# Dilated LSTMs: states kept in two more orders (even and odd apart, by position modulo twelve)

## What was changed

Two more copies of the states are kept. After p = 1 VectorE writes each graph's states with the even positions first and the odd ones behind, so the windows of two read 256 neighbours. The states for p = 3 and 4 lie in `h_dozens` by position modulo twelve, 12 rows of 44 (42 or 43 used, the rest zero): GpSimd copies the even positions there after p = 1, VectorE writes the odd ones after p = 2 and the results of p = 3. A window's step then reads whole rows, 352 columns in place of 340 for p = 3 and 264 in place of 256 for p = 4. The outputs are gathered in `h_out` in plain order, three quarters of them summed from both parts by GpSimd, the last quarter written by the last step of p = 4 on VectorE, which no longer splits it; TensorE turns them with one transpose in place of two matmuls. The unused recurrent weights of p = 1 go, and `ig`, `fc` and `tc` are put into buffers that are there already.

```diff
+TWELVE = 12
+RUN = 44
+PADDED = TWELVE * RUN
+FULL = N // TWELVE
+REST = N % TWELVE // 2
+WINDOWS = {2: N // 2, 3: PADDED // 3, 4: PADDED // 4}
...
-        steps += [(p, s, q, N // p, "igfo" if s else "igo") for s in range(p) for q in range(2)]
+        steps += [(p, s, q, WINDOWS[p], "igfo" if s else "igo") for s in range(p) for q in range(2)]
...
-def windows(tile, k):
-
-    p, s, q, w, _ = LSTM[k]
+def windows(h, dozens, k):
+    p, s, q, _, _ = LSTM[k]
     if p == 1:
-        return tile[:, q]
-    return tile[:, 2 * q:2 * q + 2, s:s + p * (w - 1) + 1:p]
-
-
-def flat(tile, k):
-
-    p, s, q, w, _ = LSTM[k]
+        return h[:, q]
+    if p == 2:
+        return h[:, 2 * q:2 * q + 2, s * WINDOWS[2]:(s + 1) * WINDOWS[2]]
+    return dozens[:, 2 * q:2 * q + 2, s::p]
+def in_windows(tile, k):
+    p, w = LSTM[k][0], LSTM[k][3]
     if p == 1:
-        return tile
-    return tile[:, 0:2 * w].rearrange("p (b w) -> p b w", b=2)
+        return tile[:, 0:w]
+    if p == 2:
+        return tile[:, 0:2 * w].rearrange("p (b w) -> p b w", b=2)
+    return tile[:, 0:2 * w].rearrange("p (b r a) -> p b r a", b=2, a=RUN)
...
-        whh_s = sb("d_whh_split", [P, 2, SKIPS, 4 * D], F32R)
+        whh_s = sb("d_whh_split", [P, 2, SKIPS - 1, 4 * D], F32R)
...
+        h_dozens = sb("d_h_dozens", [P, 2, GB, TWELVE, RUN], F32R)
+        h_out = sb("d_h_out", [P, GB, PADDED])
...
-        ig = sb("d_ig", [P, 2, N])
-        fc = sb("d_fc", [P, 2, N])
-        tc = sb("d_tc", [P, 2, N])
...
+            credit(pool, evens, joined)
+            pool.memset(f(h_dozens[:]), 0.0).then_inc(cleared, 1)
+            pool.wait_ge(cleared, 1)
...
+            def copy_evens(g, b):
+                wait_apart(pool, h2_lo, g, b)
+                src, dst = h_s[:, :, b, 0:WINDOWS[2]], h_dozens[:, :, b, 0::2]
+                pool.tensor_copy(dst[:, :, 0:REST, FULL], src[:, :, FULL * 6:])
+                pool.tensor_copy(dst[:, :, :, 0:FULL],
+                                 src[:, :, 0:FULL * 6].rearrange("p h (a r) -> p h r a", r=6)).then_inc(evens.sem, 1)
+            def join(g, b):
+                wait_apart(pool, h2_lo, g, THIRD + b // 2)
+                wait_apart(pool, turned, g, b - GB)
+                hi, lo = (f(h_dozens[:, h, b]).rearrange("p (u r) a -> p u r a", u=3)[:, :, 0:3] for h in range(2))
+                dst = h_out[:, b].rearrange("p (a u r) -> p u r a", u=3, r=4)[:, :, 0:3]
+                pool.tensor_tensor(dst, hi, lo, ALU.add).then_inc(joined.sem, 1)
+            def body(g, ahead):
+                for b in range(GB):
+                    copy_evens(g, b)
+                if ahead:
+                    split(pool, g, 1)
+                for b in range(GB):
+                    join(g, b)
+                roots(g)
             with pool.Fori(0, NG - 1) as g:
-                split(pool, g, 1)
-                roots(g)
-            roots(NG - 1)
+                body(g, True)
+            body(NG - 1, False)
...
+            def halves(src, k):
+                p, s, q, w, _ = LSTM[k]
+                if s < p - 1:
+                    return [(src[:, 0:columns(k)], lambda h: cell_s[:, k % 2, h, 0:columns(k)])]
+                if p == 1:
+                    return [(src.rearrange("p (w s) -> p s w", s=2),
+                             lambda h: h_s[:, h, q].rearrange("p (s w) -> p s w", s=2))]
+                if p == 2:
+                    both = src.rearrange("p (b w) -> p b w", b=2)
+                    odd = lambda h: h_dozens[:, h, 2 * q:2 * q + 2, 1::2]
+                    return [(both[:, :, FULL * 6:], lambda h: odd(h)[:, :, 0:REST, FULL]),
+                            (both[:, :, 0:FULL * 6].rearrange("p b (a r) -> p b r a", r=6),
+                             lambda h: odd(h)[:, :, :, 0:FULL])]
+                return [(in_windows(src, k), lambda h: h_dozens[:, h, 2 * q:2 * q + 2, s::p])]
             def output(g, k):
                 p, s, q, _, _ = LSTM[k]
                 w = columns(k)
-                gk, hk = gates[:, k % 2], h2[:, k % 2, 0:w]
-                hi, lo = ((flat(cell_s[:, k % 2, 0], k), flat(cell_s[:, k % 2, 1], k)) if s < p - 1 else
-                          (windows(h_s[:, 0], k), windows(h_s[:, 1], k)))
+                gk, hk = gates[:, k % 2], h2[:, k % 2]
                 wait(dve, gate_tanh, g, gate_number(k, "o"))
                 wait(dve, state_tanh, g, k)
-                dve.scalar_tensor_tensor(hk, gk[:, 3, 0:w], 1.0, tc[:, k % 2, 0:w], ALU.add, ALU.mult
+                if (p, s) == (SKIPS, SKIPS - 1):
+                    dst = h_out[:, 2 * q:2 * q + 2].rearrange("p b (a r) -> p b r a", r=TWELVE)[:, :, s::p]
+                    o, t = in_windows(gk[:, 3], k), in_windows(gk[:, 2], k)
+                    for b in range(2):
+                        last = dve.scalar_tensor_tensor(dst[:, b], o[:, b], 1.0, t[:, b], ALU.add, ALU.mult)
+                    last.then_inc(h2_done.sem, 1)
+                    return
+                dve.scalar_tensor_tensor(hk[:, 0:w], gk[:, 3, 0:w], 1.0, gk[:, 2, 0:w], ALU.add, ALU.mult
                                          ).then_inc(h2_done.sem, 1)
                 wait(dve, h2_done, g, k)
-                dve.tensor_copy(hi, flat(h2[:, k % 2], k)).then_inc(h2_hi.sem, 1)
+                for src, dst in halves(hk, k):
+                    last = dve.tensor_copy(dst(0), src)
+                last.then_inc(h2_hi.sem, 1)
                 wait(dve, h2_hi, g, k)
-                dve.tensor_tensor(lo, flat(h2[:, k % 2], k), f(hi), ALU.subtract).then_inc(h2_lo.sem, 1)
+                for src, dst in halves(hk, k):
+                    last = dve.tensor_tensor(dst(1), src, f(dst(0)), ALU.subtract)
+                last.then_inc(h2_lo.sem, 1)
...
+                        if p == 3:
+                            wait(pe, evens, g, 2 * q + 1)
...
-                        out = out if p == 1 else out.rearrange("p (b w) -> p b w", b=2)
+                        out = in_windows(out, k)
...
-                                        [windows(h_s[:, h], k) for h in range(2)], True, s == 0)
+                                        [windows(h_s[:, h], h_dozens[:, h], k) for h in range(2)], True, s == 0)
...
-                        wait(pe, h2_lo, g, K - 2 + b // 2)
+                        wait(pe, h2_done, g, K - 2 + b // 2)
+                    wait(pe, joined, g, b)
                     for c in range(C):
                         cols = slice(c * P, (c + 1) * P)
-                        for h in range(2):
-                            last = pe.matmul(ps[:, b, cols], h_s[:, h, b, cols], ident_r[:], start=h == 0, stop=h == 1)
+                        last = pe.transpose(ps[:, b, cols], h_out[:, b, cols], ident[:])
```

More of the change, by code:

```diff
@@ L634, in dilated @@
         wih_s = sb("d_wih_split", [P, 2, SKIPS, 4 * D], F32R)
-        whh_s = sb("d_whh_split", [P, 2, SKIPS, 4 * D], F32R)
+        whh_s = sb("d_whh_split", [P, 2, SKIPS - 1, 4 * D], F32R)
         gate_b = sb("d_gate_bias", [P, SKIPS, 4])
         ident = sb("d_ident", [P, P])
-        ident_r = sb("d_ident_r", [P, P], F32R)
         b_stack = sb("d_b_stack", [96, 2, D], F32R)
@@ L730, in dilated @@
             wih = tb("d_wih", [P, SKIPS, 4 * D])
-            whh = tb("d_whh", [P, SKIPS, 4 * D])
+            whh = tb("d_whh", [P, SKIPS - 1, 4 * D])
             bih = tb("d_bih", [P, SKIPS, 4])
@@ L754, in _ @@
                 sp.dma_start(wih[:], d["WihT"]).then_inc(w_in, 16)
-                sp.dma_start(whh[:], d["WhhT"]).then_inc(w_in, 16)
+                sp.dma_start(whh[:], d["WhhT"][:, 1:]).then_inc(w_in, 16)
             @block.gpsimd
@@ L789, in _ @@
                 dve.tensor_copy(wg_s[:, 0], wg[:])
-                dve.tensor_copy(ident_r[:], ident[:])
                 dve.tensor_tensor(gate_b[:], bih[:], bhh[:], ALU.add).then_inc(dve_lo, 1)
@@ L852, in dilated @@
         ig_done, fc_done = count("d_ig_done", LATER), count("d_fc_done", LATER)
-        state_done, state_tanh, h2_done, h2_hi, h2_lo = (
-            count("d_" + n, K) for n in ("state_done", "state_tanh", "h2_done", "h2_hi", "h2_lo"))
-        turned = count("d_turned", GB)
+        state_done, state_tanh, h2_done = (count("d_" + n, K) for n in ("state_done", "state_tanh", "h2_done"))
+        h2_hi, h2_lo = (count("d_" + n, K - 2) for n in ("h2_hi", "h2_lo"))
+        THIRD = next(k for k, t in enumerate(LSTM) if t[0] == 3 and t[1] == 2)
+        evens, joined, turned = (count("d_" + n, GB) for n in ("evens", "joined", "turned"))
+        cleared = sem("d_dozens_cleared")
         block = ctx.enter_context(nc.Block())
@@ L885, in state_tanhs @@
                 wait(act, state_done, g, k)
-                act.activation(tc[:, k % 2, 0:columns(k)], state[:, k % 2, 0:columns(k)], ACT.Tanh,
+                act.activation(gates[:, k % 2, GATE["g"], 0:columns(k)], state[:, k % 2, 0:columns(k)], ACT.Tanh,
                                scale=0.5).then_inc(state_tanh.sem, 1)
@@ L916, in _ @@
             norm.start_dve(dve)
```

(11 more changed lines are left out.)

## The program it belongs to

```python
def _lstm_last(Wih, Whh, bih, bhh, xs):      # xs [windows, p, 128]
    def step(carry, x_t):
        h, c = carry
        g = x_t @ Wih.T + h @ Whh.T + bias
        i, f, gg, o = jnp.split(g, 4, axis=-1)
        c = sigmoid(f) * c + sigmoid(i) * tanh(gg)
        h = sigmoid(o) * tanh(c)
...
for p in range(1, MAX_SKIP + 1):
    nw = Tv // p                             # Tv = 512
    wins = h[:, :nw * p, :].reshape(Bv * nw, p, Hd)
    last = _lstm_last(Wih[p - 1], Whh[p - 1], bih[p - 1], bhh[p - 1], wins)
    idx = jnp.arange(nw) * p + (p - 1)
    h = h.at[:, idx, :].set(last.reshape(Bv, nw, Hd))
```

## Where the time went without the edit

| | |
|---|---|
| time, median of 3 runs (lowest, highest) | 1568.3 us (1566.65, 1570.5) |
| the profiled execution: time, span | 1568.49 us, 1566.7 us |
| busy: TensorE, VectorE, ScalarE, GpSimd | 1395.0, 889.4, 589.4, 263.5 us |
| the window 460 to 940 us, most of the LSTMs: TensorE, VectorE, ScalarE | 463.99, 279.79, 215.57 us |

### Profiler output for the unedited kernel

The page is one execution under the profiler, slowest core; times in us unless marked ns, Lnnn a source line. Parts: engine busy times, 40 slices in busy tenths (PEclk is TensorE's granted clock), DMA queues, the critical chain, the costliest instruction groups (busy, mean ns, idle before and its releaser), DMA issues. The chain is left out here.

```text
span 1566.7 us, 22560 instructions
## 1 busy us (share of the span) xinstructions
PE 1395.0 (89%) x6528; PEld 1036.8 (66%) x6528; DVE 889.4 (57%) x2504; ACT 589.4 (38%) x1111; POOL 263.5 (17%) x317
## 2 busy tenths in 40 slices
PE   5799999995989989999999991977489999999997
PEld 3688888894857976885796681866345555555553
DVE  6713433433454575566457457449646667666764
ACT  2211112020254444435444441432145555555554
POOL 0044243313020030011001003315300101111111
PEclk9899999998799999999999995987679999999998
DMA  6001000002000000000000002000043332323320
GB/s 173 0 29 27 7 20 13 13 0 72 14 1 1 1 1 0 0 0 0 0 0 0 1 1 103 1 1 0 2 109 68 68 76 65 83 67 74 74 48 21
DMA packets 39348, 48.36 MB, mean 31 GB/s; under 512 B 5494, under 2 KB 23420, under 8 KB 39036
## 3 DMA queue, kind: packets, MB, share of 16 engines
q1 hardware_dynamic: 39292, 47.69, 12.1%
HBM read 18.31 MB, written 4.19 MB: 14 GB/s over the span
## 5 line engine op out<-in xcount | busy, mean ns | idle before, releaser
L1708 DVE CUSTOM_DVE_ANT_0 t_masked<-t_banks,t_mask 128x512 f32<-128x512 f32 x256 | 176.1, 689 | 117.1 <-PE t_banks L1788 114.3
L880 ACT ACTIVATE d_gates<-d_banks,d_gate_bias 128x256 f32<-128x256 f32 (+2 forms) x312 | 162.9, 566 | 108.6 <-PE d_banks L98 105.1
L1639 ACT ACTIVATE t_prob<-t_banks 128x512 f32<-128x512 f32 x256 | 153.5, 600 | 124.4 <-PE t_banks L1807 122.4
L96 PE MATMUL d_banks<-d_h_split,d_wih_split 128*128 128x256 f32 (+2 forms) x312 | 149.1, 478 | 14.4 <-DVE d_h_split L720 10.6
L97 PE MATMUL d_banks<-d_h_split,d_wih_split 128*128 128x256 f32 (+2 forms) x312 | 148.4, 476 | 0.0
L98 PE MATMUL d_banks<-d_h_split,d_wih_split 128*128 128x256 f32 (+2 forms) x312 | 148.2, 475 | 0.0
L1805 PE MATMUL t_banks<-t_stack 98*128 98x512 f32 x256 | 126.4, 494 | 0.9 <-ACT t_stack L1666 0.7
L1819 PE MATMUL t_banks<-t_prob,t_v 128*64 128x512 f32 x512 | 123.8, 605 | 0.0
L134 POOL TENSOR_SCALAR ln_var_eps<-ln_mean_var 128x4 f32<-128x4 f32 x48 | 12.7, 264 | 583.4 <-DVE ln_mean_var L126 583.4
L1788 PE MATMUL t_banks<-t_stack 96*128 96x512 f32 x256 | 105.3, 414 | 0.6 <-DVE t_low L1708 0.6
L1807 PE MATMUL t_banks<-t_mask_t,t_ident_r 128*128 128x512 f32 x256 | 101.3, 396 | 0.0
(11 more groups left out here) (340 smaller groups left out, 3254.3 us busy)
## 6 DMA issues: line engine op xcount, KB each, us to landing
t_stack<-t_qk SPq DMA_DIRECT2D x192, 128.0 KB, 2.4
x_all<-in_x SPq DMA_DIRECT2D x16, 256.0 KB, 4.4
xt<-in_xT SPq DMA_DIRECT2D x16, 256.0 KB, 2.6
out<-x_all SPq DMA_DIRECT2D x16, 256.0 KB, 2.3
s_adjt<-in_adjT SPq DMA_DIRECT2D x1, 1024.0 KB, 7.1
s_adj<-in_adj SPq DMA_DIRECT2D x1, 1024.0 KB, 9.4
d_at<-in_adjT SPq DMA_DIRECT2D x1, 1024.0 KB, 5.5
d_wih<-in_WihT SPq DMA_DIRECT2D x1, 1024.0 KB, 5.0
```

The lines of the kernel that those rows point to most:

```text
L96: pe.matmul(out, lhs[0], rhs[0], start=start, stop=False)
L880: act.activation(gates[:, k % 2, GATE[gate], 0:columns(k)], ps[:, n % RING, 0:columns(k)], ACT.Tanh, bias=gate_b[:, p - 1, GATE[gate]:GATE ...
L1639: act.activation(prob[:, m % 4, c], ps[:, T + t % 2], ACT.Exp, scale=-1.0).then_inc(exp_done.sem, 1)
L1708: dve.tensor_tensor_reduce(masked[:, t % 2], ps[:, S + t % 2], mask[:, c], 1.0, -BIG, ALU.add, ALU.min, low[:, m % 4, c:c + 1]).then_inc(m ...
```

## Expected

It took TensorE to bound the LSTM stage: gapless reads save 110 us, the steps' chain takes back 24, clearing costs 3, the shorter end saves 5, in sum -88 us. It predicted 1480 us, range 1455 to 1512.

## Measured

Change in run time: -4.3%.

The changed kernel takes 1500.53 us (median of four runs, 1499.37 to 1503.09) against 1568.03 us before on the same chip: ratio 0.957, 95% interval 0.9552 to 0.9588, 67.5 us less.

The account below looks back on a forecast made before the run.

Parts of the forecast that it names:

- the strided reads run at half the rate: LSTM matmuls against WihT: strided reads cost 0.88 ns a column, gapless ones 0.45; at 512 columns 0.45 against 0.23 us.
- TensorE's time is the stage's: LSTM stage: TensorE binds, busy 30.80 of 31, 26.00 of 26 and 35.00 of 35 us in three stretches of a group.
- 110 us for the reads with the padded widths: WihT matmuls of p=2, 3 and 4: gapless reads, less padding of WhhT products, save 27.6 us a group, 110 in four.
- 24 us that the steps' own chain of tanh and VectorE would take back: LSTM steps: a faster TensorE meets waits on tanh and VectorE, 6 us a group given back, 24 us.
- 3 us for clearing the padded copy: Clearing the padded copy of the states, done once: costs about 3 us.
- 5 us for the shorter end: End of each group: last output not split, half the turning matmuls; about 1.3 us a group, 5 us saved.
- GpSimd's copies and sums as a danger: GpSimd at some 8 us each: next split late, TensorE waits about 30 us a group, near 1580 us; slower 0.03.

## Afterwards

### Why the prediction was right, and where its sum was off

The main cause of the outcome, 1568.0 to 1500.5 us, is the gapless read. With only the reads made gapless the kernel before took 1472.1 us, 96.5 us less; with only the reads put back to every second, third or fourth state the changed kernel took 1585.5 us, 85 us more. In the traces a matmul of 512 columns starts 0.45 us after the one before with strided reads and 0.23 to 0.24 us without, and TensorE was the engine that bound the stage before: in its LSTM part (from the first matmul against WihT to the last that turns the outputs) it was busy for 486.6 of 505.2 us.

The readings below rest on that part in five kernels: before; with only the reads made gapless; the same with the padded widths; the whole change; and the whole change without GpSimd's large copies and sums (length; busy of PE, PEld, DVE, ACT, POOL; PEclk, DMA share, GB/s):

```profile
439.80:945.00 505.20, 486.64 (x2176) 378.09 (x2176) 299.26 (x671) 230.51 (x451) 37.46 (x48) 0.98 0.00 0
438.60:845.10 406.50, 372.81 (x2176) 329.21 (x2176) 296.45 (x671) 225.89 (x451) 37.53 (x48) 0.98 0.00 0
438.20:858.70 420.50, 387.26 (x2176) 341.73 (x2176) 298.94 (x671) 228.76 (x451) 37.47 (x48) 0.95 0.00 0
439.00:872.40 433.40, 385.01 (x2112) 338.38 (x2112) 320.32 (x668) 229.21 (x450) 88.09 (x96) 0.93 0.00 0
440.80:851.00 410.20, 379.77 (x2112) 332.75 (x2112) 303.22 (x668) 229.03 (x450) 56.35 (x81) 0.95 0.00 0
```

Point by point:

- That the strided reads run at half the rate, and that TensorE's time is the stage's: right. Three steps, 2, 3 and 4 elements, cost the same 0.9 ns a column, against 0.45 without gaps. The prediction read TensorE's full load from three stretches that it took for p = 2, 3 and 4; by the starts of the matmuls the third begins inside p = 3 (778 us, p = 4 starts at 786.8), which changes nothing, since TensorE is busy throughout.
- 110 us for the reads with the padded widths, less 24 us that the steps' own chain of tanh and VectorE would take back: right in size. Gapless reads with those widths and nothing else of the change gained 84.4 us (1568.0 to 1483.6), so 25.6 us were given back. By the rows above 14.7 of them are waits of TensorE (idle for 18.6 us before and 33.2 with the padded reads), most of them for VectorE's outputs, as the prediction said. The rest lies in TensorE's busy time, which fell by 99.4 us and not by 110 while the granted clock went from 0.98 to 0.95; the prediction has no clock in its sum, so the fit of 24 to 25.6 is in part luck.
- 3 us for clearing the padded copy and 5 us for the shorter end, together -2: a little small. From the padded reads alone to the whole change without GpSimd's large copies and sums the time falls by 6.3 us (1483.6 to 1477.3); the end of a group shortens from 21.4 to 18.9 us in the traces, and no run takes these edits apart. VectorE waits for the clearing, but the LSTMs' first matmul starts at 439.0 us against 439.8 before: nothing is lost on the whole.
- **The step that failed** is a term that the sum did not have. The prediction took GpSimd's copies and sums as a danger only if they were slow themselves (8 us each, so that the next group's split into high and low parts came late). They are not, 1.1 to 1.6 us a copy. But a VectorE operation that begins beside one is held for nearly the rest of it, 1.65 in place of 0.68 us, 1.30 in place of 0.43, and these operations are the ones that TensorE waits for at the end of p = 1 and at the start of p = 4. Without the large copies and sums the changed kernel took 1477.3 us: they cost 23.2 us. The forecast of 1480 us is that of the kernel without them. The measured time lies inside the stated range because the range is 57 us wide; as far as this term goes, that is luck.

The account, by runs: 1568.6, less 96.5 for the gapless reads, plus 11.5 for the padding, less 6.3 for the shorter end and the other edits, plus 23.2 for GpSimd's copies and sums, is 1500.5 us. (The kernel before took 1568.0 to 1568.6 us beside these runs; each term is the difference of two neighbouring runs, so they add up by themselves.) Of the 42.5 us between the 110 that the rate of the reads promised and the 67.5 measured, 23.2 are thus GpSimd's copies and sums, and 25.6 less 6.3 the chain, the clock and the other edits.

Of the 23.2 us 18.0 are waits: with GpSimd's copies and sums TensorE is idle for 48.4 us of its LSTM part, without them for 30.4. The other 5.2 are in its busy time, 385.0 and 379.8 us for the same 2112 matmuls. TensorE's clock has a part in that, and no run holds it fixed. In the changed kernel it goes down to its lower level, 1.2 GHz, after waits. By stretch, around the wait of 4.01 us that the end of p = 1 leaves:

```profile
568.00:572.00 4.00, 0.03 (x1) 0.00 (x0) 3.86 (x7) 1.84 (x3) 1.48 (x2) 1.00 0.00 0
572.00:575.50 3.50, 3.46 (x9) 2.80 (x10) 2.74 (x4) 2.01 (x3) 3.24 (x4) 0.59 0.00 0
575.50:592.00 16.50, 16.50 (x72) 13.38 (x71) 12.97 (x17) 8.67 (x13) 7.76 (x7) 0.98 0.00 0
```

TensorE stands still from 568 to 572 us, is then granted 0.59 of its clock for 3.5 us, and 0.98 after. Over the LSTMs the granted clock is 0.93 after (440 to 870 us) and 0.98 before (440 to 940 us), so (1 - 0.93) x 430 = 30 us of clock were withheld, against 10; without GpSimd's copies and sums it is 0.95 of 410 us, 20 us. A wait such as this one costs more than itself.

What the experiments refuted: that the split of the next group's input, which the copies push from the end of a group into p = 2, is part of the loss. With the split moved back ahead of the copies p = 2 of the second group stayed at 26.7 us and the kernel took 1505.9 us, 5 us more than the changed kernel. Nor did the padded widths lengthen TensorE's waits: it was idle for 33.7 us without and 33.2 with them.

### What to carry to other kernels

Price a strided operand of a matmul by its starts, against a gapless one of the same width in the same trace; where TensorE binds, a second copy in the right order can pay for itself: here the gapless reads were worth 96.5 us, and the copies, sums and padding took 34.7 of it back. But put the copying where nothing waits: work given to an idle GpSimd is paid by the VectorE operations that begin beside it, and what counts is whether the chain that the fast engine now waits for runs through those operations. When an engine is made twice as fast, list the waits that it hid before, and look for TensorE's clock behind each.

### What the runs showed of the hardware

- A matmul whose moving operand is read in steps of 2, 3 or 4 fp32 elements takes about twice the time of a gapless one, the same for each column at all three: 0.45 us for 512, 0.31 for 352, 0.24 for 264 columns, against 0.24, 0.16 and 0.13. Runs of 44 elements cost nothing. The Trainium skill, page "SBUF — State Buffer", section "Door 1: The DMA port swizzle (why `[64,N]` ≈ `[32,N]`)", gives SBUF lines of 16 bytes, in which two accesses to a line reach full bandwidth. By that a step of 2 fp32, two to a line, would be free; the trace disagrees, 0.46 us against 0.24, and decides.
- VectorE and GpSimd slow one another. VectorE's operation went from 0.68 to 1.65 us beside a copy, and in all 32 cases in which one began during a copy or sum of GpSimd it took longer by what was left of that, less 0.12 to 0.15 us: the two hardly ran side by side. GpSimd's cast of 512 columns took 0.60 to 0.62 us with the split moved ahead of the copies, around the end of a group, against 1.07 to 1.10 in p = 2. The Trainium skill, "GPSIMD Engine Reference", section "8. Key points", says that GpSimd shares its SBUF interfaces with VectorE, with contention for operations in a 2-port mode or with two SBUF inputs. The trace agrees for the two-input operations (1.65 us). A cast with one input is held as well (1.30 for 0.43 us); whether it runs in such a mode no run shows.
- VectorE's own gathering: 512 columns written even and odd apart, read in steps of 2, take 0.43 us for the cast and 0.69 us for the difference, as without the steps before, but the 504 odd states read in steps of 6 take 0.64 us for the cast and 1.09 us for the difference, in the run without GpSimd's copies.
